# Graph attention with residual layer norm: the batch maximum turned from a broadcast column, and layer-norm squares taken without a mean

### What does this kernel compute?

```python
# x: (16, 1024, 256) f32, adj: (16, 1024, 1024) int32 of 0 and 1
# (hidden = x; a_rel: (5, D), t_rel: (5, T), time_w: (T,))
e_struct = jnp.einsum('bid,bjd,rd->bijr', hidden, hidden, a_rel)
tenc = cos(A_interval[..., None] * time_w)          # A_interval is adj
e_time = jnp.einsum('bijt,rt->bijr', tenc, t_rel)
e = leaky_relu(e_struct + e_time, negative_slope=0.2)
sel = take_along_axis(e, clip(adj - 1, 0, 4)[..., None], axis=-1)[..., 0]
alpha = where((adj >= 1) & (adj <= 5), sel, -9e15)
alpha = softmax(alpha, axis=-1)
h = jnp.einsum('bij,bjd->bid', alpha, hidden)
out = layernorm(x + h)          # over D, eps 1e-5
```

### What was edited?

The column of maxima is no longer spread by VectorE: TensorE transposes it through a zero-stride broadcast, and it does so ahead of the step's attend and into the second attend bank, in which the next step's attend waits until VectorE has reduced it. ScalarE squares (row sum - 256 y) instead of (y - mean), so the separate row mean goes and the scale becomes 1/D^3. The first guess of the reciprocal root is one operation in place of two. The check of a batch gets one operation more, a bound on the squares, and the final check comes after the last normaliser.

```diff
@@ -35,7 +37,7 @@
 TWO_PI_LO = 2.0 * math.pi - TWO_PI_HI - TWO_PI_MID
 RSQRT_MAGIC = float(0x5F3759DF)
 NEWTON_STEPS = 3
-NEWTON_OPS = 3 + 3 * NEWTON_STEPS
+NEWTON_OPS = 2 + 3 * NEWTON_STEPS
 
 PLACES = 7
 
...
@@ -144,12 +146,12 @@
         pT_lo = sb("pT_lo", [P, 2, TILES, P], F32R)
         y = sb("y", [P, 2, TILES, D])
         maxes = sb("maxes", [P, 2, GROUPS])
-        column_max = sb("column_max", [P, 1])
-        spread_max = sb("spread_max", [P, P])
+        column_max = sb("column_max", [P, 2])
         neg_max = sb("neg_max", [P, 2])
         inv = sb("inv", [P, PAIR])
         stats = sb("stats", [P, 6])
-        moments = sb("moments", [P, 2, TILES, 2])
+        g_moments = sb("g_moments", [P, 2])
+        squared = sb("squared", [P, 2, TILES])
         row_sums = sb("row_sums", [P, PAIR])
         squares = sb("squares", [P, D], BF16)
         rstd = sb("rstd", [P, 2, TILES])
...
@@ -478,9 +478,10 @@
 
             def row_squares(q, loop):
                 half, c = q // TILES % 2, q % TILES
-                until_all(act, loop, (mean_ready, q + 1, PAIR), (moments_ready, q, PAIR))
-                act.activation(squares[:], y[:, half, c, :], ACT.Square, bias=moments[:, half, c, 0:1],
-                               accum_out=moments[:, half, c, 1:2]).then_inc(moments_ready, 1)
+
+                until_all(act, loop, (y_ready, q + 1, PAIR), (squared_ready, q, PAIR))
+                act.activation(squares[:], y[:, half, c, :], ACT.Square, bias=row_sums[:, q % PAIR:q % PAIR + 1], scale=-float(D),
+                               accum_out=squared[:, half, c:c + 1]).then_inc(squared_ready, 1)
 
             def steep_scores(s, loop):
                 batch, half = s // TILES, s // TILES % 2
...
@@ -549,16 +550,14 @@
 
         @block.vector
         def _(dve):
-            def newton_rsqrt(k, result, value, tmp, scale=1.0 / D):
+            def newton_rsqrt(k, result, value, tmp, scale=1.0 / D ** 3):
                 if k == 0:
                     return dve.tensor_scalar(value, value, scale, EPS, ALU.mult, ALU.add)
                 if k == 1:
-                    return dve.tensor_scalar(result.bitcast(I32), value.bitcast(I32), 1, None, ALU.logical_shift_right)
-                if k == 2:
-                    return dve.tensor_scalar(result.bitcast(I32), result.bitcast(I32), -1.0, RSQRT_MAGIC, ALU.mult, ALU.add)
+                    return dve.tensor_scalar(result.bitcast(I32), value.bitcast(I32), -0.5, RSQRT_MAGIC, ALU.mult, ALU.add)
+                if k % 3 == 2:
+                    return dve.tensor_tensor(tmp, result, result, ALU.mult)
                 if k % 3 == 0:
-                    return dve.tensor_tensor(tmp, result, result, ALU.mult)
-                if k % 3 == 1:
                     return dve.scalar_tensor_tensor(out=tmp, in0=tmp, scalar=-0.5, in1=value, op0=ALU.mult, op1=ALU.mult)
                 return dve.scalar_tensor_tensor(out=result, in0=tmp, scalar=1.5, in1=result, op0=ALU.add, op1=ALU.mult)
 
...
@@ -637,13 +636,11 @@
 
             def column_maximum(n, loop):
                 until(dve, group_stored, (n + 1) * GROUPS, loop, 2 * GROUPS)
-                dve.tensor_reduce(column_max[:], maxes[:, n % 2, :], AX_X, ALU.max).then_inc(column_max_ready, 1)
-                until(dve, column_max_ready, n + 1, loop, 2)
-                dve.tensor_scalar(spread_max[:], ones[:], column_max[:, 0:1], None, ALU.mult).then_inc(spread_ready, 1)
+                dve.tensor_reduce(column_max[:, n % 2:n % 2 + 1], maxes[:, n % 2, :], AX_X, ALU.max).then_inc(column_max_ready, 1)
 
             def batch_maximum(n, loop):
                 until(dve, max_turned, n + 1, loop, 2)
-                dve.tensor_reduce(neg_max[:, n % 2:n % 2 + 1], ps_x[:, 0, 0, :], AX_X, ALU.max, negate=True).then_inc(neg_max_ready, 1)
+                dve.tensor_reduce(neg_max[:, n % 2:n % 2 + 1], ps_o[:, 1, 0:P], AX_X, ALU.max, negate=True).then_inc(neg_max_ready, 1)
 
             def invert(q, loop):
                 until(dve, o_ready, q + 1, loop, PAIR)
...
@@ -655,11 +652,6 @@
                                          in1=x_rows[:, q % PAIR, :], op0=ALU.mult, op1=ALU.add,
                                          accum_out=row_sums[:, q % PAIR:q % PAIR + 1]).then_inc(y_ready, 1)
 
-            def row_mean(q, loop):
-                until_all(dve, loop, (y_ready, q + 1, PAIR))
-                dve.tensor_scalar(moments[:, q // TILES % 2, q % TILES, 0:1], row_sums[:, q % PAIR:q % PAIR + 1], -1.0 / D, None,
-                                  ALU.mult).then_inc(mean_ready, 1)
-
             def normaliser(q, place, loop):
 
                 k = (q % TILES - 3) * PLACES + place
...
@@ -667,25 +659,27 @@
                 if not 0 <= k <= NEWTON_OPS or not present(n * TILES, loop) or n == B - 1:
                     return
                 half = n % 2
-                mean, var = moments[:, half, :, 0], moments[:, half, :, 1]
+                sums, var = row_sums[:, half * TILES:(half + 1) * TILES], squared[:, half, :]
                 if k == 0:
-                    until(dve, moments_ready, (n + 1) * TILES, loop, PAIR)
+                    until(dve, squared_ready, (n + 1) * TILES, loop, PAIR)
                 else:
                     until(dve, norm_step, n * NEWTON_OPS + k, loop, 2 * NEWTON_OPS)
                 if k < NEWTON_OPS:
                     newton_rsqrt(k, rstd[:, half, :], var, newton[:]).then_inc(norm_step, 1)
                 else:
-                    dve.tensor_tensor(shift[:, half, :], mean, rstd[:, half, :], ALU.mult).then_inc(norm_ready, 1)
+                    dve.scalar_tensor_tensor(out=shift[:, half, :], in0=sums, scalar=-1.0 / D, in1=rstd[:, half, :],
+                                             op0=ALU.mult, op1=ALU.mult).then_inc(norm_ready, 1)
 
             def normaliser_of_last(part):
                 first, last = LAST_PARTS[part]
-                mean, var = moments[:, 1, first:last, 0], moments[:, 1, first:last, 1]
+                sums, var = row_sums[:, TILES + first:TILES + last], squared[:, 1, first:last]
                 result = rstd[:, 1, first:last]
-                dve.wait_ge(moments_ready, ALL - TILES + last)
+                dve.wait_ge(squared_ready, ALL - TILES + last)
                 for k in range(NEWTON_OPS):
                     newton_rsqrt(k, result, var, newton[:, first:last]).then_inc(norm_step, 1)
                     dve.wait_ge(norm_step, (B - 1 + part) * NEWTON_OPS + (k + 1))
-                dve.tensor_tensor(shift[:, 1, first:last], mean, result, ALU.mult).then_inc(norm_ready, 1)
+                dve.scalar_tensor_tensor(out=shift[:, 1, first:last], in0=sums, scalar=-1.0 / D, in1=result,
+                                         op0=ALU.mult, op1=ALU.mult).then_inc(norm_ready, 1)
 
             def check_batch(n, loop):
 
...
@@ -694,12 +688,16 @@
                 until(dve, inv_ready, (n + 1) * TILES, loop, PAIR)
                 dve.tensor_scalar(good[:, 0:TILES], batch_inv, INV_LOW, None, ALU.is_ge).then_inc(good_step, 1)
                 dve.tensor_scalar(good[:, TILES:TILES + 1], neg_max[:, half:half + 1], -SCORE_LIMIT, None, ALU.is_ge).then_inc(good_step, 1)
-                until(dve, good_step, 5 * n + 2, loop, 10)
+                until(dve, good_step, 6 * n + 2, loop, 12)
                 dve.scalar_tensor_tensor(out=good[:, 0:TILES], in0=batch_inv, scalar=INV_HIGH, in1=good[:, 0:TILES],
                                          op0=ALU.is_le, op1=ALU.mult).then_inc(good_step, 1)
                 dve.scalar_tensor_tensor(out=good[:, TILES:TILES + 1], in0=neg_max[:, half:half + 1], scalar=SCORE_LIMIT,
                                          in1=good[:, TILES:TILES + 1], op0=ALU.is_le, op1=ALU.mult).then_inc(good_step, 1)
-                until(dve, good_step, 5 * n + 4, loop, 10)
+                until(dve, good_step, 6 * n + 4, loop, 12)
+                until(dve, squared_ready, (n + 1) * TILES, loop, PAIR)
+                dve.scalar_tensor_tensor(out=good[:, 0:TILES], in0=squared[:, half, :], scalar=SQUARES_LIMIT, in1=good[:, 0:TILES],
+                                         op0=ALU.is_le, op1=ALU.mult).then_inc(good_step, 1)
+                until(dve, good_step, 6 * n + 5, loop, 12)
                 dve.tensor_tensor(all_good[:], all_good[:], good[:], ALU.min).then_inc(good_step, 1)
 
             def step(q, loop):
...
@@ -711,14 +709,14 @@
                 normaliser(q, 1, loop)
                 if q % TILES == 5 and present(q + 3, loop):
                     column_maximum(q // TILES + 1, loop)
+                if q % TILES == 6 and present(q + 2, loop):
+                    batch_maximum(q // TILES + 1, loop)
                 if q % TILES == 4 and present(q - 4 - TILES, loop):
                     check_batch(q // TILES - 1, loop)
                 normaliser(q, 2, loop)
                 if q % 2 == 1 and present(q - 1 + PREP, loop):
                     lower_xT(q - 1 + PREP, loop)
                 normaliser(q, 3, loop)
```

(36 more changed lines are left out.)

### What did one profiled run look like?

The page is one execution under the profiler, slowest core; times in us unless marked ns, Lnnn a source line. Parts: engine busy times, 40 slices in busy tenths (PEclk is TensorE's granted clock), DMA queues, the critical chain, the costliest instruction groups (busy, mean ns, idle before and its releaser), DMA issues.

```text
span 727.0 us, 18734 instructions
## 1 busy us (share of the span) xinstructions
PE 698.3 (96%) x5416; PEld 667.8 (92%) x5416; DVE 624.2 (86%) x1717; ACT 529.4 (73%) x1018; POOL 449.7 (62%) x514
## 2 busy tenths in 40 slices
PE   7799999999999999999999999999999999999794
PEld 7699999999989999899998999989999999999794
DVE  4787898989979998799987999799897999998775
ACT  5577777778777777777777777776877677777673
POOL 2656567484764858558484665747667394766940
PEclk9999999999999999999999999999999999999998
DMA  5975658587575966749476594856847486585612
GB/s 133 278 252 167 181 176 223 157 226 198 163 216 180 236 189 191 184 156 270 148 228 186 155 267 141 237 177 172 247 154 232 148 224 200 163 231 153 170 42 88
DMA packets 149757, 137.00 MB, mean 188 GB/s; under 512 B 84160, under 2 KB 133312, under 8 KB 149696
## 3 DMA queue, kind: packets, MB, share of 16 engines
q1 hardware_dynamic: 148384, 136.35, 65.1%
q10 hardware_dynamic: 1312, 0.01, 0.1%
HBM read 100.67 MB, written 16.78 MB: 162 GB/s over the span
## 4 chain that ended last, share of the span: by engine, by line
PE 82%; DVE 6%; issue 5%; POOL 3%; ACT 2%; DMA 0%; DVEq 0%; SPq 0%; POOLq 0%; ACTq 0%
PE ps_o L867 44%; PE ps_scores L845 25%; PE ps_sT L830 6%; PE ps_x L857 3%; PE ps_sT L831 3%; DVE pT_lo L612 3%; POOL y L423 1%; DVE probs L607 1%; DVE ax_lo L621 1%; POOL bits L409 1%; POOL x_hi L415 1%; ACT pT_hi L457 1%; DVE leaky L634 1%; DVE y L654 0%; ACT leaky L491 0%
## 5 line engine op out<-in xcount | busy, mean ns | idle before, releaser
L867 PE MATMUL ps_o<-x_hi,pT_hi 128*128 128x258 f32 x1024 | 299.2, 292 | 10.3 <-DVE pT_lo L612 6.2
L867 PE MATMUL ps_o<-x_hi,pT_lo 128*128 128x258 f32 x1024 | 290.5, 284 | 0.0
L867 PE MATMUL ps_o<-x_lo,pT_hi 128*128 128x258 f32 x1024 | 289.5, 283 | 0.0
L409 POOL TENSOR_SCALAR bits<-adj_rows 128x1024 bf16<-128x1024 int32 x128 | 140.1, 1095 | 189.9 <-PE ps_sT L831 170.6
L491 ACT ACTIVATE leaky<-ps_scores,steep_c 128x256 f32<-128x256 f32 (+2 forms) x192 | 111.7, 584 | 162.8 <-PE ps_scores L845 160.2
L867 PEld LDWEIGHTS ps_o<-x_hi,pT_hi 128*128 128x128 f32 x1024 | 194.4, 190 | 12.8 <-issue 7.2
L867 PEld LDWEIGHTS ps_o<-x_lo,pT_hi 128*128 128x128 f32 x1024 | 194.9, 190 | 0.6
L867 PEld LDWEIGHTS ps_o<-x_hi,pT_lo 128*128 128x128 f32 x1024 | 194.0, 189 | 0.0
L612 DVE TENSOR_TENSOR pT_lo<-probs,pT_hi 128x1024 fp32r<-128x1024 f32 x128 | 176.7, 1380 | 6.1 <-ACT pT_hi L457 4.6
L457 ACT ACTIVATE pT_hi<-probs 128x1024 fp32r<-128x1024 f32 x128 | 134.6, 1051 | 14.5 <-PE ps_o L867 14.5
L417 POOL TENSOR_TENSOR x_lo<-x_rows,x_hi 128x256 fp32r<-128x256 f32 x128 | 137.5, 1074 | 10.7
(11 more groups left out here) (80 smaller groups left out, 948.8 us busy)
## 6 DMA issues: line engine op xcount, KB each, us to landing
adj_rows<-in_adj_dram SPq DMA_DIRECT2D x128, 512.0 KB, 3.8
x_prep<-in_x_dram SPq DMA_DIRECT2D x64, 256.0 KB, 2.9
x_rows<-in_x_dram SPq DMA_DIRECT2D x64, 256.0 KB, 3.0
out_dram<-y SPq DMA_DIRECT2D x30, 512.0 KB, 3.8
maskT<-bits SPq DMA_TRANSPOSE x128, 2.9
out_dram<-y SPq DMA_DIRECT2D x1, 768.0 KB, 3.7
out_dram<-y SPq DMA_DIRECT2D x1, 256.0 KB, 3.1
a_cols<-in_L_gnn_a_rel_dram ACTq DMA_DIRECT2D x2, 2.5 KB, 3.2
```

What stands on the lines that cost most here:

```text
L409: pool.tensor_scalar(bits[:, j % BITS_SLOTS, :], adj_rows[:, j % ADJ_SLOTS, :], -1.0, MASKED, ALU.add, ALU.mult).then_inc(bits_ready, 1)
L867: last = pe.matmul(ps_o[:, q % 2, 0:DS], left[:, q % 2, a, :], right[:, half, a, :], start=(a == 0 and m == 0), stop=(a == TILES - 1 and m ...
```

### How fast was the old version?

| | |
|---|---|
| time, median of 3 | 729.56 us (727.75 to 731.39) |
| profiled execution, its own time / its span | 728.81 / 727.0 us |
| busy: TensorE, VectorE, ScalarE, GpSimd | 698.3, 624.2, 529.4, 449.7 us |
| chain that ended last | TensorE 82%, VectorE 6%, issue 5%, GpSimd 3% |
| TensorE waits by the list of waits (total, times, longest) | VectorE pT_lo 6.2, 5, 1.5; GpSimd x_lo 4.1, 1, 4.1; VectorE ax_lo (scores) 3.5, 2, 2.0; VectorE suspect 2.8, 1, 2.8; VectorE ax_lo (turn) 1.7, 1, 1.7 |
| VectorE waits for TensorE | inv 21.8 (11 times); neg_max 5.7 (10 times) |

### What was predicted before the run?

TensorE, busy 698.3 of 727.0 us, was taken to bound the kernel. Terms: -1 us in the loop, +0.7 for the turn, -1.2 at the end, a few tenths at the start: about -2, near 727.6 us, range 724.8 to 730.3.

### What happened to the run time?

Run time stayed within half a per cent, down by 0.28%.

| | before | after |
|---|---|---|
| time, median of 20 runs | 729.63 us (727.75 to 732.3) | 727.99 us (726.68 to 730.18) |
| ratio | | 0.9972, 95% interval 0.9961 to 0.9983 |
| profiled execution, its own time / its span | 728.81 / 727.0 us | 728.62 / 726.8 us |
| busy: TensorE, VectorE, ScalarE, GpSimd | 698.3, 624.2, 529.4, 449.7 us | 698.7, 609.0, 529.4, 456.4 us |

The gain is 2.0 us by the ratio (0.0028 x 729.6), with an interval of 1.2 to 2.8 us. The two profiled executions are only 0.2 us apart: that of before is one of the shorter runs of its kernel, that of after one of the longer. So the traces are read for what each wait costs, and the timed ratios for the sums. A loop pass is the stretch of 16 row tiles that every engine repeats; a boundary is the point where one pass ends and the next begins. The turn is TensorE's transpose of the column of maxima.

A forecast was written before the change was run, and what follows sets the result against it.

The forecast's parts named there:

- What leaves VectorE counts only where TensorE waits for it: Whole kernel: of about 19 us of row means taken off VectorE, nearly all in the loop is slack.
- VectorE comes 0.15 to 0.3 us sooner to the five waits, about 1 us in all: Loop, one pT_lo wait a pass, 1.0 to 1.5 us each: VectorE arrives sooner, about 1 us gained in all.
- The turn costs 0.5 us in five batches, and the saved row means give back about 0.7 us a batch: 0.5 to 1 us lost: Loop, transpose ahead of the attend: holds TensorE some 0.5 us in five of sixteen batches, 2.5 us without relief.
- The relief: Loop, five steps before the transpose: row means saved give back about 0.7 us a batch, less the new check.
- At the end the last shift comes 1.2 us earlier: Kernel end: without mean, check and one operation the last shift comes about 1.2 us earlier, counted as 1.2 us gained.
- A few tenths at the start: Start of the kernel: a few tenths of a us counted in the sum, with no further reason given.
- The strongest way to a slower end: Loop: turn and the attend's neg_max wait hold TensorE 0.4 us in each of 16 batches, 6.4 us more, about 734 us.

### Why the total was met and the terms were not

The forecast was 2 us less, from 1 us of shorter waits in the loop, 0.7 us lost to the new turn (TensorE's transpose of the column of maxima, now ahead of the attend), 1.2 us at the end and a few tenths at the start. Measured were 2.0 us less (ratio 0.9972, 0.9961 to 0.9983). That the sum came out so well is luck: the waits in the loop fell by more than was forecast, the turn cost more than was forecast, and the end gave nothing.

The main cause of the measured gain is the row mean that left VectorE. With the row mean alone taken out of the kernel before, the time fell by 2.9 us (ratio 0.996, interval 0.9944 to 0.9976), and the five waits of TensorE for pT_lo, one in the first step of each loop pass (the 16 row tiles that the loop repeats), fell from 6.2 to 3.7 us. The new turn took part of that back: with the turn alone the kernel took 1.2 us more (ratio 1.0017, 1.0002 to 1.0032), and the changed kernel with the turn put back behind the attend had a ratio of 0.9949 (0.993 to 0.9967) instead of 0.9972. The pass itself shows both: 87.23 us before, 86.66 us without the row mean, 87.73 us with the turn alone, and 87.28 us with the whole change.

**"What leaves VectorE counts only where TensorE waits for it"** held. VectorE lost 15.2 us of busy time (624.2 to 609.0), and the kernel 2.0 us.

**"VectorE comes 0.15 to 0.3 us sooner to the five waits, about 1 us in all"** was too small: the waits fell from 6.2 to 3.0 us. The step that failed is taking the row mean at its busy time of 0.15 us. The mean reads the sum that the instruction before it has just accumulated, and waits for it by a semaphore. These are VectorE's rows at the first of these boundaries before the change (start us, us, engine, line, operation):

```profile
210.45 0.17 DVE L650 RECIPROCAL inv<-ps_o 128x1 f32<-128x1 f32 x1 [3.50 <-PE ps_o L867]
210.76 0.48 DVE L654 SCALAR_TENSOR_TENSOR y<-ps_o,inv,x_rows 128x256 f32<-128x256 f32 x1
211.17 0.08 DVE L654 DVE_READ_ACCUMULATOR y<-ps_o,inv,x_rows 128x1 f32 x1
211.36 0.15 DVE L660 TENSOR_SCALAR moments<-row_sums 128x1 f32<-128x1 f32 x1
211.59 0.56 DVE L634 CUSTOM_DVE_ANT_0 leaky<-ps_scores,leaky 128x384 f32<-128x384 f32 x1
...
212.07 1.22 DVE L612 TENSOR_TENSOR pT_lo<-probs,pT_hi 128x1024 fp32r<-128x1024 f32 x1
```

And these are the same after it:

```profile
210.32 0.17 DVE L647 RECIPROCAL inv<-ps_o 128x1 f32<-128x1 f32 x1 [3.16 <-PE ps_o L863]
210.63 0.48 DVE L651 SCALAR_TENSOR_TENSOR y<-ps_o,inv,x_rows 128x256 f32<-128x256 f32 x1
211.04 0.08 DVE L651 DVE_READ_ACCUMULATOR y<-ps_o,inv,x_rows 128x1 f32 x1
211.04 0.55 DVE L633 CUSTOM_DVE_ANT_0 leaky<-ps_scores,leaky 128x384 f32<-128x384 f32 x1
...
211.51 1.22 DVE L611 TENSOR_TENSOR pT_lo<-probs,pT_hi 128x1024 fp32r<-128x1024 f32 x1
```

From the start of the accumulator's read to the start of the leaky operation it was 0.42 us with the mean between them, and is 0 without. From the reciprocal to pT_lo it was 1.62 us and is 1.19 us, and so at all five boundaries: 5 x 0.43 = 2.15 us, twice the forecast. The other 1.0 us of the 3.2 us is no work that the change took away. It lies ahead of the reciprocal, which starts 3.25 to 3.73 us after the attend before it began in the kernel before and 3.23 to 3.39 us in the kernel after; in the other runs this distance varied from 3.20 to 4.00 us, also between kernels with the same loop, and its cause stays open.

**"The turn costs 0.5 us in five batches, and the saved row means give back about 0.7 us a batch: 0.5 to 1 us lost"**: the first half was right, 0.29 to 0.53 us in five batches, 2.4 us in all. The relief, the second half, is the step that failed. From the attend at 300 us to the end of column_max it was 24.01 us before and 24.05 us after, and VectorE was busy for 22.2 of 23.6 us and for 22.4 of 23.7 us of this stretch. With the new turn alone, all row means still there, a hold was 0.38 us. What swallowed the saved time is seen in the kernel after, in the same stretch one loop pass earlier. First VectorE's small operations of the batch check:

```profile
230.88 0.15 DVE L694 SCALAR_TENSOR_TENSOR good<-neg_max,good 128x1 f32<-128x1 f32 x1
231.07 0.92 DVE L698 SCALAR_TENSOR_TENSOR good<-squared,good 128x8 f32<-128x8 f32 x1
...
232.48 0.72 DVE L562 SCALAR_TENSOR_TENSOR rstd<-newton,rstd 128x8 f32<-128x8 f32 x1
233.23 0.17 DVE L670 SCALAR_TENSOR_TENSOR shift<-row_sums,rstd 128x8 f32<-128x8 f32 x1
```

And GpSimd's operations over the same time:

```profile
230.94 1.05 POOL L409 TENSOR_SCALAR bits<-adj_rows 128x1024 bf16<-128x1024 int32 x1 [3.01 <-PE ps_sT L827]
231.94 0.41 POOL L415 TENSOR_SCALAR x_hi<-x_rows 128x256 fp32r<-128x256 f32 x1
232.44 0.73 POOL L417 TENSOR_TENSOR x_lo<-x_rows,x_hi 128x256 fp32r<-128x256 f32 x1
```

An operation of 128x8 that otherwise takes 0.17 us took 0.92 us and ended at 231.99 us, where the conversion of GpSimd ended. The next long one, 0.72 us, ended at 233.20 us, with the split of x at 233.17 us. VectorE is set back by GpSimd there, and GpSimd is released by TensorE's transposes (its 3.01 us wait): what VectorE has gained before that point it loses there. Before the change the same place shows 0.86 us, ending at 232.58 us where the conversion ended at 232.56 us. The Trainium skill, page "SBUF — State Buffer", section "SBUF: two separate sides", says that VectorE and GpSimd share one pair of ports as an exclusive lock, that a VectorE instruction with two SBUF inputs competes with a GpSimd instruction that reads SBUF, and that the loser waits for the whole instruction; the ends just given agree with it.

No run took GpSimd's conversion away, but the kernel before without its row mean shows both cases in one execution. In the pass that begins at 300 us the check's operation ran just ahead of the conversion:

```profile
318.59 0.17 DVE L694 SCALAR_TENSOR_TENSOR good<-inv,good 128x8 f32<-128x8 f32 x1
318.71 1.05 POOL L408 TENSOR_SCALAR bits<-adj_rows 128x1024 bf16<-128x1024 int32 x1 [3.00 <-PE ps_sT L825]
```

One pass later it came behind the start of the conversion:

```profile
405.39 1.05 POOL L408 TENSOR_SCALAR bits<-adj_rows 128x1024 bf16<-128x1024 int32 x1 [3.05 <-PE ps_sT L825]
405.60 0.85 DVE L694 SCALAR_TENSOR_TENSOR good<-inv,good 128x8 f32<-128x8 f32 x1
```

From the attend at the boundary to the end of column_max it was 23.1 us in two of this kernel's five passes, the first case among them, and 23.9 us in the other three. So VectorE keeps what it saved only where its operations slip ahead of GpSimd's. In the kernel after this happened in none of the five passes (23.88 to 24.08 us).

**"At the end the last shift comes 1.2 us earlier"**: it did, by 1.3 us. Of these, 0.9 us lie behind the last reciprocal (3.8 us from it to the end of the last shift instead of 4.6 us); the other 0.4 us were there when the last reciprocal began. That this shortens the kernel by as much is the step that failed: the span ended 10.0 us behind the last reciprocal, before 9.8 us. With the final check put back ahead of the last normaliser in the changed kernel, the last shift came 0.7 us later, but the span ended 9.4 us behind the last reciprocal, and the time was 728.08 us (ratio 0.997, interval 0.9954 to 0.9985, as against 0.9972). Behind the last shift stands the small store. Issued 1.0 us behind the large one, it landed in 4.2 us; issued 1.8 us behind it, in 2.9 us. The gain is given back there. It is not the flag of the final check that holds the end: with the check moved alone in the kernel before, the flag was written 5.7 us behind the last reciprocal, later than in the changed kernel (5.5 us), and the span ended 9.4 us behind it. No run changed the distance between the two stores and nothing else, so that it is this distance that makes the small one slow is read from the traces. The move of the check alone had a timed ratio of 0.9978 (0.9961 to 0.9995); back in its old place in the changed kernel the check left the ratio where it was, so no share of the gain is shown for it.

**"A few tenths at the start"** did not show: the first turn waited 1.74 us for ax_lo in both kernels and began at 29.6 us in both.

**The strongest way to a slower end**, a hold of 0.4 us in all 16 batches, came about in five of them only. In the other batches of the loop the column was ready before TensorE came to the turn.

What stays open is where the 2.0 us lie in a trace. In the two profiled executions the spans differ by 0.2 us and the passes by 0.05 us (the one after is the longer), while the timed difference is 1.2 to 2.8 us. The experiments bound the terms by timed intervals of 1.1 to 1.4 us on each side, so the traces and the times agree only roughly. The start of the program varied between executions by more than a term: the first wait for pT_lo at a loop boundary ended between 211.23 and 214.53 us, and the clock granted over the first 40 us was 0.96 or 1.00. The shorter first guess of the reciprocal root was not run by itself.

### What carries over to other kernels?

A tiny operation in the middle of a chain on which the bounding engine waits is worth what its successor's start moves up when it goes (here 0.43 us), not its busy time (0.15 us), and it is worth that only at the places where the wait exists. When an instruction is moved ahead of a large block on the bounding engine, compare the end of what it needs with the start of that block in every phase of the loop; put behind the block, the same turn left no wait of its own. Time saved ahead of a point where two engines are tied to each other, or ahead of two stores that go out one behind the other, is not time saved at the end.

### What did the runs show of the hardware?

- Two stores issued one behind the other: the second, of 256 KB behind one of 768 KB, landed in 2.9 to 3.2 us when issued 1.2 to 1.8 us behind it (five traces), and in 4.2 us when issued 1.0 us behind it (two traces); the large one then took 4.1 instead of 3.7 us.
- VectorE operations of 128x8 took 0.15 to 0.17 us alone and up to 1.04 us beside GpSimd. All of 0.8 us and more, 11 to 17 in each trace, ended within 0.03 us of the end of an operation of GpSimd.
- A transpose on TensorE of one column read 128 times with stride zero took 271 to 276 ns in the medians of four traces, as against 272 ns for a full tile.
